# One attention-plus-experts layer: the routed experts in 71 blocks of 256 rows where there were 39 of 512, a position table built by products, and earlier or later transfer requests

## The chip, the cores and the metric

The kernel runs on 1 core of one Trainium2 chip. The metric is the device time in microseconds (us) of that core. Three runs of the kernel before gave 1374.67, 1375.78 and 1377.21 us, so the median is 1375.78 us. Less is better.

## The reference

The input x has 32 sequences of 256 tokens with 128 channels, 8192 tokens in all. The layer computes `x + attention(norm(x)) + experts(norm(x))`:

```python
xn = layernorm(x)
# attention, 16 heads of width 64, causal within a window of 128
Q, K, V = xn @ Wq + bq, xn @ Wk, xn @ Wv
R = xn @ Wr + br                                   # 10 position weights a head
extra  = einsum('bhtn,ntp->bhtp', R, D_ntT)        # D[n,t,p] = b_nd[n, t-p], 0 outside
logits = Q @ K^T / 8 + bias + extra                # bias is -1e9 where masked
A = softmax(logits) @ V;  attention = A @ Wproj + bproj
# experts, 8 of them, 128 -> 512 -> 128, two for each token
top2 = top_k(xn @ router_w^T, 2);  weight = softmax(top2 values)
y_e  = gelu(xn @ w1_e^T + b1_e) @ w2_e^T + b2_e
experts = sum over the token's two experts of weight * y_e
```

All inputs and outputs are float32.

## The kernel before

The program is written out by hand for five queues: TensorE (PE), VectorE (DVE), ScalarE (ACT), GpSimd (POOL) and SyncE (SP), which issues nearly all plain transfers in the order in which its code stands. Semaphores order them. It has four stages.

**Start.** x is loaded, normalised and turned (`norm_block`, `turn`, 16 blocks of 512 tokens, k = 0 to 15). The weights are centred and split into a high and a low part. The second expert weights w2 are loaded into `w2_raw`, turned on PE (`turn_w2`), copied out by ACT into `w2t` and stored to a table `w2_d` in HBM. Position terms come from a matrix `basis` of 120 rows by 512 columns, which holds the reversed table b_nd block-diagonally for 4 heads, three times over (high, low, high part); 12 transfers of 5 KB put it together, and every position unit multiplies the weights R of four heads (`rT`, brought into place by 6 transfers in `spread_weights`) with it (L1507). The result goes through `gst` to the HBM buffer `skew` and comes back with a shifted row pitch as `extra`. On SP the first read of `extra` waits until all of w2 is turned, since `extra` lies over `w2_raw` (semaphore `w2_psum`); the store of w2 to `w2_d` comes behind six such reads. DVE's first logits wait for that store (`w2_put`), as the routing's buffers lie over `w2t`.

**Sequences 0 to 17.** Attention, one sequence after another, four slots each (slot q = 4i + d), PE working on logits, values, transposes and outputs of several heads at a time. Beside it, in the same slots, DVE works out the routing in steps (`routing(q)`, q = 0 to 16), SP zeroes padding rows of the HBM buffer `x_place` (`zero_pads`, slots 14 to 16), and POOL scatters each normalised row to its two experts' places in `x_place` by indirect transfers.

**Experts.** The places are cut into blocks of 512 rows: 39 of them cover any split of 16384 rows over 8 experts. The last slots before the stage make the first requests (`first_rows`, all in slot 69). For every block b, PE turns its rows (`turn_x`, 4 transposes, L1452), multiplies block b by the first weights (`expert_in`, 12 products of 512 columns, L1441 to L1443, four hidden quarters), and then block b-1 by the second weights (`expert_out`, L1470, 16 float32 matmuls, 32 records of 128 columns). ACT casts the rows (`xb_hi`, L986) and applies gelu (L979), DVE makes the low part (`xb_lo`, L1353) and adds b2 (`yrow`, L1360), POOL splits the first weights (`split_weights`, L830 to L833).

SP's order for a block (`experts(b)`) is: the first weights of block b+2 (`first_weights`, 258 KB), the rows of block b+3 (`block_rows`), the second weights of block b (`second_weights`, 320 KB, into one of two buffers `w2b`, once `yrow` of block b-2 is made), and the store of block b-1 (`block_out`, once its `yrow` is made). The expert's number is read from the table `owner` by the engine itself (`value_load`) ahead of each weight request. `expert_out(b)` on PE waits for `w2b_in`.

**Sequences 18 to 31.** Attention again, with the gathered expert rows added and the output stored.

Of the kernel before, what the change touches and what calls it, by code (L numbers as in the profile page):

```python
# [37 lines left out]
def build(nc, X, Wq, bq, Wk, Wv, Wproj, bproj, Wr, br, b_nd, router_w, w1, b1, w2, b2, out):  # L38
# [13 lines left out]
    PLACES = (TOP * B * T - NX) // BANK + NX  # L52
    SURE = TOP * B * T // BANK
# [12 lines left out]
    with ctx:  # L66
# [73 lines left out]
        headT = sb("headT", [P, 2, T])  # L140
        xrow = sb("xrow", [P, XR, PER, E])
# [16 lines left out]
        xb_hi1 = sb("xb_hi1", [P, BANK], F32R)  # L158
        xb_lo1 = sb("xb_lo1", [P, BANK], F32R)
        top[0] = logit_at  # L160
        hid = sb("hid", [P, 2, FC, BANK])
        yrow = sb("yrow", [P, 2, PER, E])
# [3 lines left out]
        xb_hi0 = sb("xb_hi0", [P, BANK], F32R)  # L166
        xb_lo0 = sb("xb_lo0", [P, BANK], F32R)
# [36 lines left out]
        over_by = sb("over_by", [P, NX, BLOCKS])  # L204
# [4 lines left out]
        past = sb("past", [1, PLACES, NX])  # L209
        owner_f = sb("owner_f", [1, PLACES])  # L210
        num = sb("num", [P, PLACES])
        steps = sb("steps", [P, BLOCKS])
        assert top[0] <= weights_end, (top[0], weights_end)

# [8 lines left out]
        minus = sb("minus", [1, P])  # L223
        top[0] = probT_at
# [15 lines left out]
        wr_r = sb("wr_r", [P, H * NB])  # L240
        bT = sb("bT", [P, NB])
# [9 lines left out]
        x_place = nc.dram_tensor("x_place", [PLACES * BANK + BANK, E], F32)  # L251
        y_place = nc.dram_tensor("y_place", [PLACES * BANK, E], F32)
# [28 lines left out]
        basis_zero = sem("basis_zero")  # L281
        basis_in = sem("basis_in")
# [79 lines left out]
        XT_BANK, LGT_BANK, LG_BANK, W2_BANK = (4, 5), 6, 3, (0, 1, 2)  # L362
# [44 lines left out]
        spread_at, fetch_at = moves_from(4 * 4 + 1), moves_from(4 * HALF + 1)  # L407
# [30 lines left out]
        def _(sp):  # L438
# [20 lines left out]
            sp.dma_start(w2_raw[:, :, :], w2.rearrange("e h f -> h e f")).then_inc(w2_in, 16)  # L459
# [3 lines left out]


            sp.wait_ge(brev_split, 2)
            sp.wait_ge(basis_zero, 1)
# [51 lines left out]
            zeros = zero[:, :].unsqueeze(1).broadcast_to([P, PER, E])  # L518
            zero_v = x_place[:, :].rearrange("(n p r) e -> n p r e", p=P, r=PER)
# [5 lines left out]
            def zero_pads(experts_of):  # L525


                sp.wait_ge(owner_made, 1)
                for e in experts_of:
                    row = sp.value_load(pad_row[0:1, e:e + 1], min_val=0, max_val=PLACES * BANK)  # L530
                    sp.dma_start(x_place[bass.ds(row, BANK), :].rearrange("(p r) e -> p r e", r=PER), zeros).then_inc(zeroed, 16)
# [18 lines left out]
            def others(q):  # L550
# [9 lines left out]
                if 14 <= q < 17:  # L560
                    zero_pads(range(3 * (q - 14), min(3 * (q - 13), NX)))
# [6 lines left out]
            def sequence(i, more=True):  # L568
# [8 lines left out]
                if i == HALF - 1:  # L577
                    first_rows()
                positions(i, POSITIONS_OWN[2:])
                others(4 * i + 2)  # L580
                if more:
                    positions(i + 1, POSITIONS_AHEAD[:2])
                    others(4 * i + 3)
                    positions(i + 1, POSITIONS_AHEAD[2:])
# [19 lines left out]
            sp.wait_ge(basis_in, 3 * PER * 16)  # L604
            sp.wait_ge(zero_made, 1)

            def first_weights(b, u):
# [16 lines left out]
            def block_rows(b, v):  # L624
                wait_from(sp, xb_psum, b - (ROWS_AHEAD - 1))
                sp.dma_start(placed[:, v, :, :], xp_v[:, PER * b:PER * b + PER, :]).then_inc(rows_in[v], 16)

            def block_out(b, u):
                sp.wait_ge(y_made, b + 1)
                sp.dma_start(yp_v[:, PER * b:PER * b + PER, :], yrow[:, u, :, :]).then_inc(y_out[u], 16)  # L630
# [12 lines left out]
            def first_rows():  # L643

                for u in range(2):
                    sp.wait_ge(w_out[u], NX // 2 * 16)
                sp.wait_ge(biases_put, 32)
                sp.wait_ge(w2_put, 16)
                first_weights(0, 0)
                for n in range(XR):  # L650
                    sp.wait_ge(spread[n], TILES * TOP // XR * 16)
                for b in range(3):
                    block_rows(b, b)
                first_weights(1, 1)
                second_weights(0, 0)
# [25 lines left out]
        def _(pool):  # L681
# [11 lines left out]
            nc.gpsimd.memset(basis[:, :].bitcast(F32), 0.0).then_inc(basis_zero, 1)  # L693
# [60 lines left out]
            norm_block(10)  # L754
# [935 lines left out]
```

## Time and profile before

| what | value |
|---|---|
| median of three runs | 1375.78 us |
| the profiled execution, its own time | 1376.1 us |
| its span, first to last instruction | 1374.4 us |
| granted TensorE clock, mean | 0.984 of full |
| PE busy | 1314.0 us, 96% |
| DVE, ACT, POOL busy | 894.8, 946.2, 861.5 us |
| moved by DMA | 274.95 MB, mean 200 GB/s |
| packets under 512 B, under 2 KB, under 8 KB | 21180, 436839, 456424 of 456609 |

The profiled execution took 1.7 us more than its span and lies 0.3 us over the median. A busy share is an average over stages with different limits: PE is busy 96% of the span, and still waits in the start and between the second and third stage. Times in rows are from the start of the span. The columns of a timeline row are start, time taken, engine, source line, operation and tiles, count, and in brackets the idle time before it with what ended it; SPq is a transfer request on SP, and its time taken is that of the request, not of the transfer.

### The profile page before, as it was taken

What the parts mean: (1) busy time and instruction counts of PE and PEld (TensorE: products, weight loads), DVE (VectorE), ACT (ScalarE), POOL (GpSimd) and SP (SyncE); (2) the same over time, 40 slices, a digit from 0 to 9 for tenths busy, and PEclk for the clock granted to TensorE, in tenths of its full rate; (3) what the DMA queues carried; (4) which work ended last, traced back from release to release, by engine and by line L of the source; (5) the groups of instructions that cost most, each with busy time, mean ns of one, the idle gap of its engine ahead of it and who ended that gap; (6) DMA issues with size and microseconds to landing.
All of it is one profiled execution on the core that took longest, in us unless ns stands there. A gap on an engine that the chain in (4) does not pass through costs nothing. (4 is left out here: it accounts for less than half of the span.)

```text
span 1374.4 us, 34890 instructions
## 1 busy us (share of the span) xinstructions
PE 1314.0 (96%) x10589; PEld 1111.3 (81%) x10589; DVE 894.8 (65%) x3652; ACT 946.2 (69%) x2967; POOL 861.5 (63%) x1637
## 2 busy tenths in 40 slices
PE   4679998999999999998999999999999999999997
PEld 2468887888888888887899999988888888888885
DVE  5458886777777777776122222217888888888876
ACT  1567785877878787876544444448877777777784
POOL 5536655788787778884223232227777787787763
PEclk9889999999999999999999999999999999999999
DMA  8487777777777777777555555536777877777772
GB/s 264 117 241 227 232 212 225 213 219 229 215 217 223 211 220 218 233 209 206 153 166 166 165 164 164 164 108 178 222 209 206 230 207 225 209 220 218 219 204 75
DMA packets 456609, 274.95 MB, mean 200 GB/s; under 512 B 21180, under 2 KB 436839, under 8 KB 456424
## 3 DMA queue, kind: packets, MB, share of 16 engines
q1 hardware_dynamic: 448232, 255.92, 64.9%
q0 software_dynamic: 8192, 16.79, 4.0%
q8 instruction: 87, 1.43, 0.4%
q14 instruction: 98, 0.80, 0.2%
HBM read 124.19 MB, written 133.19 MB: 187 GB/s over the span
## 5 line engine op out<-in xcount | busy, mean ns | idle before, releaser
L928 ACT ACTIVATE prob<-logit,low 128x128 f32<-128x128 f32 x1024 | 401.3, 395 | 64.0 <-DVE low L1268 54.5
L1268 DVE CUSTOM_DVE_ANT_0 logit<-ps,extra 128x128 f32<-128x128 f32 x1024 | 255.1, 286 | 83.9 <-PE ps L1545 42.3
L797 POOL TENSOR_SCALAR prob<-prob,inv 128x128 f32<-128x128 f32 x512 | 187.6, 366 | 178.8 <-DVE inv L1285 178.1
L1545 PEld LDWEIGHTS ps<-qk 64*128 64x128 f32 x2048 | 166.9, 188 | 59.1 <-issue 47.3
L1545 PE MATMUL ps<-qk 64*128 64x256 f32 (+1 forms) x2048 | 203.1, 338 | 0.0
L1564 PE MATMUL ps<-probT,val 128*64 128x256 f32 (+1 forms) x2048 | 194.7, 332 | 3.5 <-DVE acc L1328 3.5
L1250 DVE TENSOR_TENSOR probT<-ps,keep 128x512 f32<-128x512 f32 x256 | 175.3, 685 | 31.5 <-PE ps L1532 29.0
L928 ACT ACTIVATION_READ_ACCUMULATOR prob<-logit,low 128x1 f32 x1024 | 193.3, 189 | 0.0
L799 POOL TENSOR_SCALAR prob<-prob,inv 128x128 f32<-128x128 f32 x512 | 186.9, 365 | 0.0
L918 ACT COPY qk<-ps 128x512 f32<-128x512 f32 x256 | 150.0, 586 | 41.0 <-PE ps L1545 28.2
L1564 PEld LDWEIGHTS ps<-probT,val 128*64 128x64 f32 x2048 | 127.0, 136 | 55.9 <-issue 2.1
L1441 PE MATMUL ps<-xq_hi,wqk_hi 128*128 128x256 f32 x512 | 166.6, 325 | 1.8 <-ACT qk L918 1.0
L1532 PE MATMUL ps<-ident,prob 128*128 128x128 f32 x1024 | 156.4, 275 | 2.4 <-POOL prob L799 1.9
L1360 DVE TENSOR_TENSOR yrow<-ps,w2b 128x512 f32<-128x512 f32 x39 | 27.0, 692 | 196.2 <-PE ps L1470 196.2
L778 POOL DMA_INDIRECT x_place<-xrow,place x128 | 128.7, 1005 | 34.7 <-issue 34.7
L1470 PEld LDWEIGHTS ps<-w2b,hid 128*128 128x128 f32 x1248 | 145.2, 192 | 3.4
L789 POOL DMA_INDIRECT yget<-y_place,place x128 | 126.2, 986 | 32.6 <-issue 32.6
L1278 DVE COPY gst<-ps 128x512 f32<-128x512 f32 x126 | 87.0, 691 | 90.4 <-PE ps L1507 90.4
L1443 PE MATMUL ps<-xq_hi,wqk_lo 128*128 128x256 f32 x512 | 145.5, 284 | 0.0
L1470 PE MATMUL ps<-w2b,hid 128*128 128x128 f32 x1248 | 145.4, 275 | 0.0
L1442 PE MATMUL ps<-xq_lo,wqk_hi 128*128 128x256 f32 x512 | 144.3, 282 | 0.0
L1532 PEld LDWEIGHTS ps<-ident,prob 128*128 128x128 f32 x1024 | 125.9, 141 | 22.3 <-POOL prob L799 6.5
(185 smaller groups left out, 2618.1 us busy)
## 6 DMA issues: line engine op xcount, KB each, us to landing
skew<-gst SPq DMA_DIRECT2D x384, 256.0 KB
extra<-skew SPq DMA_DIRECT2D x256, 256.0 KB, 3.5
w2b<-w_d SPq DMA_DIRECT2D x39, 320.0 KB, 3.4
rT<-r_hi SPq DMA_DIRECT2D x128, 80.0 KB
w1raw<-w_d SPq DMA_DIRECT2D x39, 258.0 KB, 2.8
placed<-x_place SPq DMA_DIRECT2D x39, 256.0 KB, 3.2
y_place<-yrow SPq DMA_DIRECT2D x39, 256.0 KB, 2.2
rT<-r_lo SPq DMA_DIRECT2D x64, 80.0 KB
```

What stands on the lines that cost most here:

```text
L797: nc.gpsimd.tensor_scalar(prob[:, h, 0:P], prob[:, h, 0:P], inv[:, h, 0:1], 1.0, ALU.mult, ALU.mult).then_inc(norm_made, 1)
L799: nc.gpsimd.tensor_scalar(prob[:, h, P:], prob[:, h, P:], inv[:, h, 1:2], 1.0, ALU.mult, ALU.mult).then_inc(norm_made, 1)
L918: nc.scalar.copy(qk[:, pair % 2, :, :].rearrange("p n k -> p (n k)"), ps[:, KEY_BANK, :]).then_inc(key_made, 1)
L928: ins = nc.scalar.activation(prob[:, h % PB, cols], logit[:, h % LB, cols], ACT.Exp, scale=-1.0, bias=low[:, h % LB, t:t + 1], accum_out=t ...
L1250: nc.vector.tensor_tensor(probT[:, h:h + 2, 0:2 * P], src, keep[:, 0:2 * P].unsqueeze(1).broadcast_to([P, 2, 2 * P]), ALU.mult)
L1268: ins = nc.vector.tensor_tensor_reduce(out=logit[:, h % LB, cols], in0=ps[:, b + n, cols], in1=extra[:, h, cols], scale=1.0, scalar=BIG, o ...
L1441: nc.tensor.matmul(dst, a_hi, b_hi, start=start, stop=False)
L1443: return nc.tensor.matmul(dst, a_lo, b_hi, start=False, stop=stop)
L1470: mm = nc.tensor.matmul(ps[:, Y_BANK[u], t * P:(t + 1) * P], hid[:, u, c, t * P:(t + 1) * P], w2b[:, u, c * P:(c + 1) * P], start=(c == 0) ...
L1532: mm = nc.tensor.transpose(ps[:, PT_BANK, a:a + P], prob[:, (2 * pair + n) % PB, k * P:(k + 1) * P], ident[:, :])
L1545: mm = nc.tensor.matmul(ps[:, S_BANK[pair % 2][n], cols], qk[rows, pair % 2, 0, q], qk[rows, pair % 2, 1, k], start=True, stop=True)
L1564: mm = nc.tensor.matmul(ps[DQ * n:DQ * n + DQ, HEAD_BANK, q], val[:, s, v:v + DQ], probT[:, hh % 4, p], start=(s == 0), stop=(s == 1), ski ...
```

## The change

Four parts.

1. **Blocks of 256 rows.** `ROWS = 256` takes the place of 512 in the expert stage: 71 places, of which 64 are sure to be full; a block has 2 transposes, 12 products of 256 columns and 8 matmuls in `expert_out` (16 records), a row transfer of 128 KB either way, and the same two weight transfers of 258 and 320 KB. Padding transfers are 128 KB each. `second_weights` takes the expert's number from the register that `first_weights` of the same block has read, two blocks earlier, and reads the table no more. Some buffers move to other addresses.
2. **`basis` by products.** POOL makes three small selection matrices; PE forms the rows (2 matmuls of 128 columns) and the group mask (1 of 4 columns) in one bank, DVE copies the mask and multiplies. The 12 transfers of 5 KB go.
3. **Transfers in another order at the start.** w2 is requested behind the six `rT` transfers instead of ahead of the `skew` fill. Position units run at k = 5 to 9 instead of 4 to 8, `turn_w2` at k = 7 to 10 instead of 5 to 8 over two banks instead of three; the first `keys` stand after k = 14; POOL's block 13 stands ahead of `wv_lo`.
4. **Slots.** The routing steps from q = 10 on stand one slot earlier, with that the padding (slots 13 to 15) and the scatter (from slot 16). `first_rows` is spread over slots 69, 70 and 71.

```diff
+    ROWS = BANK // 2
+    RT = ROWS // P
+    STEPS = B * T // ROWS
-    PLACES = (TOP * B * T - NX) // BANK + NX
-    SURE = TOP * B * T // BANK
+    PLACES = (TOP * B * T - NX) // ROWS + NX
+    SURE = TOP * B * T // ROWS
...
-        XT_BANK, LGT_BANK, LG_BANK, W2_BANK = (4, 5), 6, 3, (0, 1, 2)
+        XT_BANK, LGT_BANK, LG_BANK, W2_BANK, BASIS_BANK = (4, 6), 2, 3, (0, 1), 5
...
-        spread_at, fetch_at = moves_from(4 * 4 + 1), moves_from(4 * HALF + 1)
+        spread_at, fetch_at = moves_from(4 * 4), moves_from(4 * HALF + 1)
...
-            sp.dma_start(w2_raw[:, :, :], w2.rearrange("e h f -> h e f")).then_inc(w2_in, 16)
             sp.wait_ge(fill_made, 1)
...
-            for part, src in enumerate((brev_hi, brev_lo, brev_hi)):
-                for n in range(PER):
-                    row = (part * PER + n) * NB
-                    sp.dma_start(basis[row:row + NB, n * P:(n + 1) * P].bitcast(F32),
-                                 src[:, :].bitcast(F32)).then_inc(basis_in, 16)
...
-                if 14 <= q < 17:
-                    zero_pads(range(3 * (q - 14), min(3 * (q - 13), NX)))
+                if 13 <= q < 16:
+                    zero_pads(range(3 * (q - 13), min(3 * (q - 12), NX)))
...
             spread_weights(0)
+            sp.dma_start(w2_raw[:, :, :], w2.rearrange("e h f -> h e f")).then_inc(w2_in, 16)
...
             def first_weights(b, u):
 
                 wait_from(sp, w1_low, b - 1)
-                e = sp.value_load(owner[0:1, b:b + 1], min_val=0, max_val=NX - 1)
+                e = expert[b] = sp.value_load(owner[0:1, b:b + 1], min_val=0, max_val=NX - 1)
...
             def second_weights(b, u):
 
                 wait_from(sp, y_made, b - 1)
-                e = sp.value_load(owner[0:1, b:b + 1], min_val=0, max_val=NX - 1)
-                sp.dma_start(w2b[:, u, :], w2_d[bass.ds(e, 1), :, :].rearrange("a p c -> p (a c)")
+                sp.dma_start(w2b[:, u, :], w2_d[bass.ds(expert[b], 1), :, :].rearrange("a p c -> p (a c)")
...
-            def first_rows():
+            def first_rows(d):
+                if d == 1:
...
+                    for n in range(XR):
+                        sp.wait_ge(spread[n], TILES * TOP // XR * 16)
+                    first_weights(0, 0)
+                    block_rows(0, 0)
+                elif d == 2:
+                    block_rows(1, 1)
+                    second_weights(0, 0)
+                else:
+                    first_weights(1, 1)
+                    block_rows(2, 2)
...
+            dve.wait_ge(basis_psum, 1)
+            nc.vector.tensor_copy(group_of[:, :], ps[0:RS, BASIS_BANK, P:P + PER]).then_inc(basis_made, 1)
+            dve.wait_ge(basis_made, 1)
+            nc.vector.tensor_tensor(basis[:, :].rearrange("p (n j) -> p n j", n=PER),
+                                    ps[0:RS, BASIS_BANK, 0:P].unsqueeze(1).broadcast_to([RS, PER, P]),
+                                    group_of[:, :].unsqueeze(2).broadcast_to([RS, PER, P]), ALU.mult).then_inc(basis_made, 1)
...
+            pe.wait_ge(brev_split, 2)
+            pe.wait_ge(pick_made, 4)
+            nc.tensor.matmul(ps[0:RS, BASIS_BANK, 0:P], pick_hi[:, :, :].rearrange("p a b -> p (a b)"),
+                             brev_hi[:, :].bitcast(F32), start=True, stop=False)
...
-                if k - 3 < len(START):
-                    unit_taken(pe, k - 4)
-                    unit(k - 3)
-                if k == 5:
+                if 0 < k - 4 < len(START):
+                    unit_taken(pe, k - 5)
+                    unit(k - 4)
+                if k == 7:
                     pe.wait_ge(w2_in, 16)
...
-                if 5 <= k < 9:
-                    turn_w2(2 * (k - 5))
-                    turn_w2(2 * (k - 5) + 1)
+                if 7 <= k < 11:
+                    turn_w2(2 * (k - 7))
+                    turn_w2(2 * (k - 7) + 1)
```

The first place is PE's order within the expert stage, one block. `placed` are the rows that a block gets, `w1b` and `w2b` its two weights, `hid` the hidden quarters. Before:

```order
L1452 MATMUL ps<-ident,placed 128x128 [waits xb_low,rows_in3]
L1452 MATMUL ps<-ident,placed 128x128 x3
L1441 MATMUL ps<-xb_hi_100,w1b 128x512 [waits hid_made,xb_low,w1_low]
L1442 MATMUL ps<-xb_lo_101,w1b 128x512
...
L1470 MATMUL ps<-w2b,hid 128x128 [waits w2b_in1,hid_made]
L1470 MATMUL ps<-w2b,hid 128x128 x15
```

And after the change, the same block:

```order
L1487 MATMUL ps<-ident,placed 128x128 [waits xb_low,rows_in3]
L1487 MATMUL ps<-ident,placed 128x128
L1476 MATMUL ps<-xb_hi_100,w1b 128x256 [waits hid_made,xb_low,w1_low]
L1477 MATMUL ps<-xb_lo_101,w1b 128x256
...
L1505 MATMUL ps<-w2b,hid 128x128 [waits w2b_in1,hid_made]
L1505 MATMUL ps<-w2b,hid 128x128 x7
```

The order and the waits are the same; each block has half the columns and half the matmuls.

The second place is SP's order within the expert stage, from the store of one block on. `y_place` is the store, TENSOR_LOAD reads the expert's number, ISA rows are register arithmetic. Before:

```order
L630 DMA y_place<-yrow 128x4x128 [waits y_made]
L610 TENSOR_LOAD owner [waits w1_low]
L610 ISA x2
L611 ISA
L611 DMA w1raw<-w_d 128x516
L626 DMA placed<-x_place 128x4x128 [waits xb_psum]
L617 TENSOR_LOAD owner [waits y_made]
L617 ISA x2
L618 ISA
L618 DMA w2b<-w_d 128x640
```

And after the change:

```order
L638 DMA y_place<-yrow 128x2x128 [waits y_made]
L619 TENSOR_LOAD owner [waits w1_low]
L619 ISA x2
L620 ISA
L620 DMA w1raw<-w_d 128x516
L634 DMA placed<-x_place 128x2x128 [waits xb_psum]
L626 ISA [waits y_made]
L626 DMA w2b<-w_d 128x640
```

The read ahead of the w2b request is gone, so that request stands right behind the row request; the four transfers and their order are the same.

The third place is SP's order in the start. `w_raw` with eight pieces of 512 is w2, `skew<-fill` fills the skew buffer. Before:

```order
L456 DMA wv_r<-in_L_attn_Wv_dram 128x1024
L459 DMA w_raw<-in_L_ffn_w_dram 128x8x512
L461 DMA skew<-fill 128x16x128 [waits fill_made]
L470 DMA basis<-brev_hi 10x128 [waits basis_zero,brev_split]
L470 DMA basis<-brev_hi 10x128 x3
L470 DMA basis<-brev_lo 10x128 x4
L506 DMA rT_70<-r_hi 40x2x256 [waits r_low]
L506 DMA rT_70<-r_hi 40x2x256 x3
L506 DMA rT_70<-r_lo 40x2x256 x2
L589 DMA wproj<-in_L_attn_Wproj_dram 128x8x128
L478 DMA skew<-gst 128x4x128 [waits g_made0,filled]
L487 DMA extra<-skew 128x4x128 [waits skew_out0,w2_psum]
```

And after the change:

```order
L469 DMA wv_r<-in_L_attn_Wv_dram 128x1024
L473 DMA skew<-fill 128x16x128 [waits fill_made]
L509 DMA rT_70<-r_hi 40x2x256 [waits r_low]
L509 DMA rT_70<-r_hi 40x2x256 x3
L509 DMA rT_70<-r_lo 40x2x256 x2
L596 DMA w_raw<-in_L_ffn_w_dram 128x8x512
L597 DMA wproj<-in_L_attn_Wproj_dram 128x8x128
L481 DMA skew<-gst 128x4x128 [waits g_made0,filled]
L490 DMA extra<-skew 128x4x128 [waits skew_out0,w2_psum]
```

The `rT` requests have nothing ahead of them but the fill, and w2 stands behind them; what follows is as before.

## Rows read from the trace of the kernel before

**Rows 1.** Windows by stage: stretch, its us, then busy us of PE, PEld, DVE, ACT, POOL, clock, DMA share, GB/s

```profile
78.00:640.00 562.00, 554.04 (x4705) 466.22 (x4707) 439.92 (x1888) 440.40 (x1515) 411.26 (x799) 0.99 0.76 219
...
655.70:924.30 268.60, 267.77 (x1865) 245.48 (x1865) 53.16 (x78) 127.28 (x194) 76.08 (x114) 0.99 0.54 157
```

**Rows 2.** Timeline, PE, one block of the expert stage

```profile
763.41 0.60 PE L1452 MATMUL ps<-ident,placed 128*128 128x128 f32 x4
763.76 0.48 PE L1441 MATMUL ps<-xb_hi,w1b 128*128 128x512 f32 x1
...
766.63 3.73 PE L1470 MATMUL ps<-w2b,hid 128*128 128x128 f32 x32
...
770.20 0.60 PE L1452 MATMUL ps<-ident,placed 128*128 128x128 f32 x4
```

**Rows 3.** Views by tile: the yrow additions of the whole stage, count and first to last start

```profile
L1360 DVE TENSOR_TENSOR yrow<-ps,w2b x39: 691/692/692, 668.2 to 923.5; 128x512 f32<-128x512 f32 x39
```

**Rows 4.** Timeline, PE, products of 256 columns in sequence work

```profile
301.61 0.28 PE L1442 MATMUL ps<-xq_lo,wqk_hi 128*128 128x256 f32 x1
...
302.21 0.39 PE L1507 MATMUL ps<-basis,rT 120*128 120x512 f32 x1
```

**Rows 5.** Timeline, DVE, SP and POOL, the same block as Rows 2

```profile
763.61 0.69 DVE L1360 TENSOR_TENSOR yrow<-ps,w2b 128x512 f32<-128x512 f32 x1 [5.09 <-PE ps L1470]
764.33 0.37 SPq L630 DMA_DIRECT2D y_place<-yrow  x1
765.46 0.36 SPq L611 DMA_DIRECT2D w1raw<-w_d  x1
765.86 0.43 SPq L626 DMA_DIRECT2D placed<-x_place  x1
767.06 0.35 SPq L618 DMA_DIRECT2D w2b<-w_d  x1
768.21 0.19 POOL L830 COPY b1b<-w1raw 128x4 f32<-128x4 f32 x1 [4.46 <-DMA w1raw<-w_d]
```

**Rows 6.** View of line 1252: a DVE operation that reads 256 columns of PSUM

```profile
L1252 DVE TENSOR_TENSOR probT<-ps,keep x256: 411/414/416, 90.3 to 1364.6; 128x256 f32<-128x256 f32 x128
```

**Rows 7.** View of the tile w2b in the expert stage: request to landing

```profile
DMA to landing us min/median/max: 2.7/3.4/4.8
```

**Rows 8.** The page's transfers: the load of w2, KB and us to landing

```profile
w_raw<-in_L_ffn_w_dram SPq DMA_DIRECT2D x1, 2048.0 KB, 11.6
```

**Rows 9.** Timelines of the start: SP, PE and DVE

```profile
37.69 3.29 SPq L506 DMA_DIRECT2D rT<-r_hi  x4
...
48.31 1.91 PE L1435 MATMUL ps<-ident,w_raw 128*128 128x128 f32 x8
...
54.38 1.04 PE L1435 MATMUL ps<-ident,w_raw 128*128 128x128 f32 x8
55.45 0.37 SPq L487 DMA_DIRECT2D extra<-skew  x1
...
78.05 0.29 DVE L1268 CUSTOM_DVE_ANT_0 logit<-ps,extra 128x128 f32<-128x128 f32 x1 [9.41 <-DMA w_d<-w2t]
```

**Rows 10.** Timelines ahead of the expert stage: SP and PE

```profile
629.77 0.37 SPq L611 DMA_DIRECT2D w1raw<-w_d  x1
...
634.50 0.36 SPq L618 DMA_DIRECT2D w2b<-w_d  x1
...
645.89 0.79 PE L1507 MATMUL ps<-basis,rT 120*128 120x512 f32 x1 [3.54 <-DVE gst L1278]
...
655.74 0.76 PE L1441 MATMUL ps<-xb_hi,w1b 128*128 128x512 f32 x1 [3.80 <-DVE xb_lo L1353]
```

**Rows 11.** Timeline, PE: two keys groups of the start, the second after a short idle time

```profile
70.31 0.36 PE L1441 MATMUL ps<-xq_hi,wqk_hi 128*128 128x256 f32 x1 [0.77 <-ACT qk L918]
70.51 0.28 PE L1442 MATMUL ps<-xq_lo,wqk_hi 128*128 128x256 f32 x1
70.63 0.28 PE L1443 MATMUL ps<-xq_hi,wqk_lo 128*128 128x256 f32 x1
```

More of the change, by code:

```diff
@@ L140, in build @@
         headT = sb("headT", [P, 2, T])
+        xrow_at = top[0]
         xrow = sb("xrow", [P, XR, PER, E])
@@ L223, in build @@
         minus = sb("minus", [1, P])
+        pick_hi = sb("pick_hi", [NB, RS // NB, NB])
+        pick_lo = sb("pick_lo", [NB, RS // NB, NB])
+        group = sb("group", [PER, 3, PER, NB])
+        assert top[0] <= probT_at
         top[0] = probT_at
@@ L583, in sequence @@
                     others(4 * i + 3)
+                    if i == HALF - 1:
+                        first_rows(3)
                     positions(i + 1, POSITIONS_AHEAD[2:])
@@ L640, in experts @@
                     block_out(b - 1, 1 - u)
-            def first_rows():
[L645 to L655, printed above, removed]
+            def first_rows(d):
+                if d == 1:
+                    for u in range(2):
+                        sp.wait_ge(w_out[u], NX // 2 * 16)
+                    sp.wait_ge(biases_put, 32)
+                    sp.wait_ge(w2_put, 16)
+                    for n in range(XR):
[8 more added lines that the diff above has]
+                    block_rows(2, 2)
             for i in range(HALF):
@@ L692, in _ @@
             nc.gpsimd.memset(fill[:, :], -NEG).then_inc(fill_made, 1)
-            nc.gpsimd.memset(basis[:, :].bitcast(F32), 0.0).then_inc(basis_zero, 1)
+            for t in (pick_hi, pick_lo):
+                nc.gpsimd.memset(t[:, :, :], 0.0).then_inc(pick_zero, 1)
+            nc.gpsimd.memset(group[:, :, :, :], 0.0).then_inc(pick_zero, 1)
+            pool.wait_ge(pick_zero, 3)
+            nc.gpsimd.affine_select(out=pick_hi[:, :, :], in_=pick_hi[:, :, :], compare_op=ALU.not_equal, fill=1.0, base=0,
+                                    pattern=[[0, RS // NB], [-1, NB]], channel_multiplier=1).then_inc(pick_zero, 1)
+            nc.gpsimd.affine_select(out=pick_lo[:, :, :], in_=pick_lo[:, :, :], compare_op=ALU.not_equal, fill=1.0, base=0,
+                                    pattern=[[0, RS // NB], [-1, NB]], channel_multiplier=1).then_inc(pick_zero, 1)
+            nc.gpsimd.affine_select(out=group[:, :, :, :], in_=group[:, :, :, :], compare_op=ALU.not_equal, fill=1.0, base=0,
+                                    pattern=[[0, 3], [-1, PER], [0, NB]], channel_multiplier=1).then_inc(pick_made, 1)
+            pool.wait_ge(pick_zero, 5)
+            nc.gpsimd.memset(pick_hi[:, PER:2 * PER, :], 0.0).then_inc(pick_made, 1)
+            nc.gpsimd.memset(pick_lo[:, 0:PER, :], 0.0).then_inc(pick_made, 1)
+            nc.gpsimd.memset(pick_lo[:, 2 * PER:, :], 0.0).then_inc(pick_made, 1)
             nc.gpsimd.memset(zero[:, :], 0.0).then_inc(zero_made, 1)
@@ L1450, in turn_x @@
                 wait_from(pe, xb_low, b - 1)
-                for t in range(PER):
+                for t in range(RT):
                     mm = nc.tensor.transpose(ps[:, XB_BANK[v % 2], t * P:(t + 1) * P], placed[:, v, t, :], ident[:, :])
@@ L1467, in expert_out @@
                 wait_from(pe, y_made, b - 1)
-                for t in range(PER):
+                for t in range(RT):
                     for c in range(FC):
@@ L1607, in _ @@
             column_sums(WR_MEAN_BANK, wr_r[:, :], br_row[:, :])
+            pe.wait_ge(brev_split, 2)
+            pe.wait_ge(pick_made, 4)
+            nc.tensor.matmul(ps[0:RS, BASIS_BANK, 0:P], pick_hi[:, :, :].rearrange("p a b -> p (a b)"),
+                             brev_hi[:, :].bitcast(F32), start=True, stop=False)
+            nc.tensor.matmul(ps[0:RS, BASIS_BANK, 0:P], pick_lo[:, :, :].rearrange("p a b -> p (a b)"),
+                             brev_lo[:, :].bitcast(F32), start=False, stop=True)
+            nc.tensor.matmul(ps[0:RS, BASIS_BANK, P:P + PER], group[:, :, :, :].rearrange("p a b c -> p (a b c)"),
+                             ident[0:PER, 0:PER], start=True, stop=True).then_inc(basis_psum, 1)
             turn(0)
```

119 lines of the change are left out of this document (63 added, 56 removed).

## The prediction, made before the changed kernel ran

> **What bounds the kernel now.** I read the windows by stage first [rows 1]. In the attention stretch from 78 to 640 us PE is busy 554.0 of 562.0 us, and in the expert stage 267.8 of 268.6 us. So each matmul record saved there is worth its own time as long as PE stays fed, and each wait put ahead of PE costs its whole length. POOL, ACT and DVE are busy 76, 127 and 53 us of the expert stage: none of them is near. The timeline of one block shows its period: the turning of rows starts at 763.41 and again at 770.20, 6.8 us later [rows 2]; of that the 32 records of `expert_out` take 3.57 us (766.63 to 770.20), so 0.112 us each, the 12 products of 512 columns 2.87 us (763.76 to 766.63), the four transposes 0.35 us. The view of `yrow` gives all blocks at once: 39 of them, first 668.2, last 923.5, so 255.3 us for 38 steps [rows 3].
>
> **Part 1, blocks of 256 rows.** This is the term that decides. PE first. Products of 256 columns start 0.12 us apart (301.61 to 302.21 are five of them) [rows 4], against 2.87/12 = 0.24 for 512. A block costs PE 0.2 (two transposes) + 1.5 (12 products, the first a little slow) + 16 x 0.112 = 1.79, in sum 3.5 us. 71 x 3.5 = 249 against 39 x 6.8 = 265: PE alone gains, because the padding shrinks from 39 x 512 = 19968 rows to 71 x 256 = 18176.
>
> Now what a block needs besides. It still takes both weights, 258 + 320 KB, and 128 KB of rows each way: 834 KB, or 0.85 MB, in a period that has halved. The stage moved 157 GB/s at a DMA share of 0.54, and attention 219 GB/s at 0.76 [rows 1]; full engines would give 219/0.76 = 288 GB/s, so transfers alone allow 0.85 MB/288 = 3.0 us. Throughput does not forbid 3.5 us, but the queue would be 84% full.
>
> The loop that I expect to bind is the one of `w2b`. Its buffer has two halves; the request for block b waits for `yrow` of block b-2, and stands on SP behind that block's store, the read of the expert's number, the first weights and the rows. I go round it from the end of `expert_out(b-2)`, called E (763.41 in the rows):
> - E to the store request: `yrow` starts at 0.20 (763.61), takes 0.69, and SP issues at 764.33, 0.92 after E [rows 5]. With 256 columns a like DVE operation takes 0.414 instead of 0.692 [rows 6], so 0.64.
> - store to first weights, read of the number included: 1.13 (764.33 to 765.46), unchanged.
> - first weights to rows 0.40, rows to w2b: before 1.20 (765.86 to 767.06), of which 0.43 is the row request and 0.77 the second read, now gone; a register operation is left, say 0.48. Together 0.88.
> - request to landing: 2.7 least, 3.4 median, 4.8 most [rows 7]. The request comes 0.7 us sooner behind the others, so it finds more queue; the rows ahead of it are half as long. These pull against each other and I keep the median, 3.4.
> - landing to the first matmul 0.07, and `expert_out(b)` 1.79.
>
> The sum is 0.64 + 1.13 + 0.88 + 3.4 + 0.07 + 1.79 = 7.91 us for two blocks, so 3.96 us a block, over PE's 3.5. Before, the same loop had room: 767.06 + 3.4 = 770.5, and the matmuls that need it stand 10 us after E, at 773.4. So PE would sit idle about 0.45 us in each block. 70 steps of 3.96 are 277.2 us against 255.3 for the 38 of before: **+21.9 us**. The bounds: PE alone, 70 x 3.5 = 245, -10.3; landing 4.1, between median and longest, T = 4.3, 301, +46, which I think too far, since long landings were rare.
>
> Filling the stage gets shorter: from the first product (655.74 [rows 10]) to the first `yrow` (668.2 [rows 3]) are 12.5 us. It holds two blocks of products and one `expert_out`; with 256 rows that is 1.5 to 2.9 (the first runs at a low clock: 0.76 us for a record that takes 0.48 in the later block) + 1.7 + 1.79 + 0.2, about 5.8: **-6.7 us** (5.9 to 7.3).
>
> The other loops hold. `w1raw` lands 2.75 after its request (768.21) and POOL's split takes 2.1 us more, so first weights asked for at E + 1.77 are ready at E + 6.6 and needed at E + 2T + 0.2 = 8.1. ACT has four gelus and a cast, half as wide; the page's 127 us over 39 blocks are 3.3 a block, 2.2 with half the columns at most. SP's four requests and one read take about 2.4 us of a period. A page rule on transfers gives another number, and its own rival, below.
>
> **Part 2 and 3, the start.** The 12 small transfers hold SP until the `rT` requests at 37.69 [rows 9]; without them these go out when the low part of R is made, near 31.7, and take 4.9 us of SP. PE's position units get their data some 6 us sooner, but they don't end the start. DVE's first logits do, at 78.05, released by the store of w2 [rows 9]. That store stands behind six reads of `extra`, the first of which went at 55.45, when w2 was turned (48.31 to 55.4). From 55.45 to 78.05 are 22.6 us that the change leaves. What moves is the end of turning. w2 is now asked for at 36.6. It took 11.6 us among other loads [rows 8], so 48.2 at the latest; its 2.1 MB at 288 GB/s take 7.3, so 43.9 at the earliest; I take 46.4. Turning then takes the 7 us it took, and ends at 53.1 instead of 55.4: **-2.3 us** (0 to -4.5). `basis` itself costs PE three matmuls and DVE two operations, some 2.3 us with their waits, in a stretch where both wait for loads; hidden. If that cover is gone, +2.
>
> **Part 4, slots.** The routing's operations grow (512 elements instead of 128, 568 instead of 312), about 1.3 us of DVE in all, in slots where PE is the one that ends; I count 0, at most +1. Padding of 128 KB instead of 256 KB is 0 to -1. `first_rows` is worth more. All its requests went out between 629.77 and 634.9, 1.6 MB at once ahead of the position transfers, and PE then waited 3.54 us for `gst` and 3.80 for the first rows [rows 10]; between them it ran at the low clock. Spread over three slots and 0.4 MB less, I expect the first wait to shrink to 1 or none and half of the second to stay: **-4.5 us** (-2 to -6).
>
> **Sum.** -2.3 - 4.5 - 6.7 + 21.9 = +8.4 us on the profiled execution's 1376.1, so 1384.5; that execution lies 0.3 over the median, so 1384.
>
> **Rivals.**
> (a) The w2b transfer lands sooner, and the change is faster. Place: the same loop. At the shortest landing seen, 2.7 [rows 7], T = 7.21/2 = 3.6, 252 us, and the total is 1376.1 - 3.3 - 13.5 = 1359. It decides from T = 3.84 downwards, which is a landing of 3.16: there the steady stage costs 13.5 more and the three other gains pay for it. For it: single blocks of before show it. Against: these are the ones with little ahead of the request, and now three requests stand close ahead of each. The Trainium skill, in "DMA: Bandwidth & Descriptors", section "Anatomy of one DMA — SWDGE (gpsimd) path", gives a transfer a fixed 2.0 us and its bytes at 436 GB/s: 2.75 us for w2b, an estimate by that page, so T = 3.63 and a total of 1361. By that rule; the trace's median of 3.4 disagrees with it, as the fit is for one transfer by itself.
> (b) PE binds after all, T = 3.5: 1376.1 - 10.3 - 13.5 = 1352. For it speaks only that PE has bound so far.
> (c) The gains and the loss cancel, T from 3.80 to 3.88.
> (d) The short waits in each block bring the clock down to its lower level. Before, a stall of 3.54 us was followed by products at the low rate [rows 10], but one of 0.77 us was not: the next products stand 0.12 apart [rows 11]. My waits are 0.45 long. Were it so throughout, a block would take 7 us of PE and the total go by 1600. The Trainium skill, in "TensorE: Matmul & The Clock Gate", section "HAM oscillation — how this bites in real kernels", describes a kernel whose transfer waits make each group start at the lower clock; by that rule (d), the trace so far speaks for the higher level.
>
> **How the numbers follow.** The forecast (T over 3.88) 0.57, (a) 0.25, (c) 0.12, (b) 0.04, (d) 0.02. A difference under 0.2%, 2.8 us, can't be told from none. Faster is (a) and (b), 0.29; the same (c), 0.12; slower 0.59. The likeliest case alone spans T = 3.88 to 4.1 and the other terms' bounds, 1377 to 1398. Downwards the range takes in T = 3.7, 1366, and half of what lies below: 1364 to 1398.
>
> **What would show it.** `w2b` waits ahead of L1505: PE idle by about 0.4 us a block, ended by the transfer, `yrow` steps near 3.96, the stage's clock at 1.0, DMA share over 0.7. Steps near 3.5 with no idle time refute it. The start: first logits near 75.7 us. Ahead of the experts: a stall under 1 us where 3.54 stood. Wrong in another way would be a wait on `w1_low` or on the rows.

## The result, and the profile after

The changed kernel takes 1415.1 us (median; 1413.5 to 1424.0), the kernel before 1375.9 us measured beside it. The ratio is 1.0294, with a 95% interval of 1.0273 to 1.0314: slower by 39 us, where 8 were forecast and 1398 was the upper end of the range. The profiled execution took 1413.65 us, its span is 1411.5.

Windows of the changed kernel by stage, columns as in [rows 1]: the sequences of the first half, the way into the expert stage, its filling, its steady part, and the rest.

```profile
73.40:623.10 549.70, 541.89 (x4613) 455.15 (x4614) 435.68 (x1860) 432.31 (x1491) 407.17 (x786) 0.99 0.76 217
623.10:646.20 23.10, 15.20 (x128) 12.07 (x128) 12.75 (x55) 13.69 (x48) 9.56 (x22) 0.89 0.82 228
646.20:653.60 7.40, 7.38 (x45) 7.38 (x45) 0.63 (x2) 4.80 (x10) 3.09 (x6) 0.66 0.65 187
653.60:959.80 306.20, 253.74 (x2084) 246.06 (x2082) 58.59 (x139) 133.77 (x344) 137.57 (x205) 0.98 0.66 191
959.80:1411.50 451.70, 439.48 (x3757) 366.90 (x3757) 360.34 (x1534) 344.13 (x1187) 330.89 (x646) 0.99 0.71 200
```

PE was busy 267.8 of 268.6 us in the expert stage of before [rows 1]; now it is idle for 52.5 of 306.2. No other engine is near its limit, and the DMA share is 0.66, less than attention's 0.76. So neither an engine nor the transfers' bandwidth is full. What is left is a closed loop: a request waits for a buffer, the buffer for PE, and PE for what the request brings. The stage marks of the two traces, each difference with its forecast:

| stretch | before | after | difference | forecast |
|---|---|---|---|---|
| span start to first logits | 78.0 | 73.4 | -4.6 | -2.3 |
| first logits to first request for weights | 551.7 | 549.7 | -2.0 | 0 |
| that request to the first expert product | 25.9 | 23.1 | -2.8 | -4.5 |
| first product to first `yrow` | 12.5 | 7.4 | -5.1 | -6.7 |
| first to last `yrow` | 255.3 | 306.2 | **+50.9** | +21.9 |
| last `yrow` to the end | 450.8 | 451.7 | +0.9 | 0 |
| sum | 1374.4 | 1411.5 | +37.1 | +8.4 |

(Rounding makes the sums differ by 0.2.) One row holds the whole miss; the misses of the others cancel. The views by tile of `yrow` and `w2b` that answer to [rows 3] and [rows 7], and what PE waited for from 645 to 960 us (total, times, longest):

```profile
L1393 DVE TENSOR_TENSOR yrow<-ps,w2b x71: 423/424/427, 653.6 to 959.8; 128x256 f32<-128x256 f32 x71
```

```profile
DMA to landing us min/median/max: 2.7/3.7/4.8
```

```profile
PE ps L1505 <- issue: 26.3, 14, 2.8
PE ps L1505 <- ACT hid L1004: 26.0, 24, 1.6
PE ps L1476 <- DVE xb_lo L1386: 6.7, 1, 6.7
```

306.2/70 = 4.37 us a block, which is called the step below. All waits in the blocks stand ahead of L1505, `expert_out`, 52.3 us in 38 places. The releasers named are not the real ones: ACT's `hid` had long been made, and "issue" names nothing. That it is the `w2b` transfer is seen from its landing: in all 38 places the first matmul starts 0.09 us after the trace has `w2b` landed. SP's requests, then PE's groups of the same blocks; this is one round of the loop that ends in one of the longest steps:

```profile
740.34 0.35 SPq L626 DMA_DIRECT2D w2b<-w_d  x1
743.56 0.37 SPq L638 DMA_DIRECT2D y_place<-yrow  x1
744.71 0.36 SPq L620 DMA_DIRECT2D w1raw<-w_d  x1
745.40 0.37 SPq L634 DMA_DIRECT2D placed<-x_place  x1
745.98 1.47 SPq L626 DMA_DIRECT2D w2b<-w_d  x1
747.49 0.44 SPq L638 DMA_DIRECT2D y_place<-yrow  x1
```

```profile
741.04 2.02 PE L1505 MATMUL ps<-w2b,hid 128*128 128x128 f32 x16 [1.71 <-issue]
742.90 0.38 PE L1487 MATMUL ps<-ident,placed 128*128 128x128 f32 x2
...
744.50 1.95 PE L1505 MATMUL ps<-w2b,hid 128*128 128x128 f32 x16
746.28 0.38 PE L1487 MATMUL ps<-ident,placed 128*128 128x128 f32 x2
...
747.81 0.28 PE L1478 MATMUL ps<-xb_hi,w1b 128*128 128x256 f32 x1
750.34 3.62 PE L1505 MATMUL ps<-w2b,hid 128*128 128x128 f32 x16 [2.25 <-issue]
753.79 0.38 PE L1487 MATMUL ps<-ident,placed 128*128 128x128 f32 x2
```

`expert_out` ends at 742.90; the store goes at 743.56 (+0.66), the first weights at 744.71 (+1.15), the rows at 745.40 (+0.69), `w2b` at 745.98 (+0.58), and PE takes it up at 750.34 (+4.36). The last step is long partly because this request alone took SP 1.47 us, where most take 0.35. Blocks come in pairs: the `w2b` asked for at 740.34 was there when PE came to it at 744.50, the next one was not. Here one thing more is seen: after the wait of 2.25 us the 16 matmuls took 3.45 us (750.34 to 753.79), where those at 741.04 took 1.86, up to the next instruction's start in both. The windows from 747.9, 750.3 and, for comparison, 739 us:

```profile
747.90:750.30 2.40, 0.19 (x2) 0.00 (x0) 0.00 (x0) 0.81 (x3) 1.48 (x3) 0.99 0.81 223
750.30:754.00 3.70, 3.67 (x19) 3.70 (x19) 0.01 (x1) 0.00 (x0) 1.69 (x4) 0.54 0.59 179
739.00:744.00 5.00, 3.29 (x29) 3.12 (x29) 0.70 (x2) 1.57 (x5) 2.81 (x5) 1.00 0.71 220
```

The granted clock was 0.54, about the lower level (1.2 GHz), for those 16 matmuls, right after this one wait. So the block cost twice: the wait, and the slow matmuls behind it.

The start, SP then PE, PE's last `turn_w2`, and DVE's first logits, which answer to [rows 9]:

```profile
31.65 3.49 SPq L509 DMA_DIRECT2D rT<-r_hi  x4
35.19 1.58 SPq L509 DMA_DIRECT2D rT<-r_lo  x2
36.81 0.49 SPq L596 DMA_DIRECT2D w_raw<-in_L_ffn_w_dram  x1
53.12 0.37 SPq L490 DMA_DIRECT2D extra<-skew  x1
```

```profile
45.35 1.94 PE L1470 MATMUL ps<-ident,w_raw 128*128 128x128 f32 x8
...
51.95 1.15 PE L1470 MATMUL ps<-ident,w_raw 128*128 128x128 f32 x8
```

```profile
73.43 0.29 DVE L1301 CUSTOM_DVE_ANT_0 logit<-ps,extra 128x128 f32<-128x128 f32 x1 [10.29 <-DMA w_d<-w2t]
```

And the way into the experts, PE, which answers to [rows 10]:

```profile
646.22 0.55 PE L1476 MATMUL ps<-xb_hi,w1b 128*128 128x256 f32 x1 [6.71 <-DVE xb_lo L1386]
...
648.92 0.63 PE L1487 MATMUL ps<-ident,placed 128*128 128x128 f32 x2
```

### The profile page after: what moved, and what is told of

Same layout as the page of the kernel before. It is cut to its first block and busy times, and to the rows that moved or that the text cites. A ratio compares the mean times of both kernels' runs of the same rounds, so it can differ in the third digit from the quotient of the medians.

```text
span 1411.5 us, 36230 instructions
## 1 busy us (share of the span) xinstructions
PE 1303.4 (92%) x10853; PEld 1115.9 (79%) x10853; DVE 903.9 (64%) x3718; ACT 956.1 (68%) x3127; POOL 927.7 (66%) x1741
## 5 line engine op out<-in xcount | busy, mean ns | idle before, releaser
L1505 PE MATMUL ps<-w2b,hid 128*128 128x128 f32 x1136 | 146.0, 283 | 52.4 <-issue 26.3
L1505 PEld LDWEIGHTS ps<-w2b,hid 128*128 128x128 f32 x1136 | 136.2, 196 | 59.9 <-ACT hid L1004 32.8
L1393 DVE TENSOR_TENSOR yrow<-ps,w2b 128x256 f32<-128x256 f32 x71 | 30.1, 424 | 236.2 <-PE ps L1505 236.2
```

The source lines that it names most:

```text
L1505: mm = nc.tensor.matmul(ps[:, Y_BANK[u], t * P:(t + 1) * P], hid[:, u, c, t * P:(t + 1) * P], w2b[:, u, c * P:(c + 1) * P], start=(c == 0) ...
```

## The experiments

The theory after the result (A): PE waits for `w2b` in a closed loop of `yrow` made, store, first weights, rows, `w2b`, landing, `expert_out`, and the loop is only longer than forecast. Rivals: (B) the transfers are simply full at this block size; (C) the loss lies in the other parts (start, slots); (D) the clock. Each time is given against the kernel before on the same chip (1377.7 us in the first four experiments, 1377.0 in the last four). Beside the changed kernel it took 1375.9, so a difference between an experiment and the changed kernel is uncertain by 1 to 2 us.

**1. All of the change but the small blocks.** Blocks of 512 rows put back.

```diff
-    ROWS = BANK // 2
+    ROWS = BANK
```

> The changed kernel with blocks of 512 rows in 39 places again, so parts 2 to 4 of the change alone. Theory: the block size costs all of the loss and the rest gains. The spans of the changed kernel show its first request for the experts 6.7 us sooner than before (623.10 against 629.77) and its first expert product 9.5 us sooner (646.22 against 655.74); with 512 rows the shorter filling is lost and the yrow steps are 6.8 again: 1376 - 9.5 = 1366.5 us, 1363 to 1370. Rival, that the three parts do nothing by themselves and 256 rows made the entry shorter: 1374 to 1376.

Measured 1375.9, ratio 0.9985 (0.9969 to 1.0). `yrow` steps are back at 6.72 us:

```profile
L1393 DVE TENSOR_TENSOR yrow<-ps,w2b x39: 690/691/692, 668.9 to 924.3; 128x512 f32<-128x512 f32 x39
```

So the small blocks cost 39 us and the other parts together are worth 2, not the 9 that I expected: a miss. The traced execution took 1380.3, the slowest of ten. In it the first logits came at 75.6 (before 78.0) and the first request at 630.4 (before 629.8), and 11.5 us of waiting stood ahead of the first product; experiment 7, with the same start, had its first request at 626.9. So these marks differ between executions, and only the medians tell what the other parts are worth. (C) falls.

**2. One link of the loop made longer.** The second read of the expert's number put back ahead of `w2b`.

```diff
                 wait_from(sp, y_made, b - 1)
-                sp.dma_start(w2b[:, u, :], w2_d[bass.ds(expert[b], 1), :, :]...
+                e = sp.value_load(owner[0:1, b:b + 1], min_val=0, max_val=NX - 1)
+                sp.dma_start(w2b[:, u, :], w2_d[bass.ds(e, 1), :, :]...
```

> The changed kernel with the second read of the expert's number put back ahead of each w2b request, 0.77 us of SP less the 0.1 of the register operation that it replaces. Loop theory (each half of w2b goes round in two periods, and every part of the round adds): 2T grows by 0.6 to 0.7, T from 4.37 to 4.70, the total by 70 x 0.33 = 23 us to 1437, less where the later request finds less queue ahead (at least 1425). Transfer theory (the 16 engines can't move 0.85 MB in less than 4.37 us): SP has spare time, so no change, 1415. PE theory: no change.

Measured 1429.8, ratio 1.0383 (1.0363 to 1.0404), 14.7 us more than the changed kernel, somewhat less than the 23 expected and over the least of 1425. The link from store to `w2b` request grew by 0.58 us for two blocks, which alone would be 0.29 x 70 = 20; the mean landing got 0.25 shorter, as the request came later behind the others, and two blocks took 9.21 us in place of 8.87. A link on no loop would have cost nothing: (A) stands, and (B), by which SP had time to spare, doesn't explain it.

**3. The link of the queue order.** `w2b` is asked for ahead of the first weights and the rows.

```diff
+                if b > 0:
+                    second_weights(b, u)
                 if b + 2 < PLACES:
                     first_weights(b + 2, u)
                 if b + 3 < PLACES:
                     block_rows(b + 3, (v + 3) % ROWS_AHEAD)
                 if b > 0:
-                    second_weights(b, u)
                     block_out(b - 1, 1 - u)
```

> The changed kernel with SP's order within a block turned: second weights first, then first weights, rows, and the store. All transfers and buffers are the same. Loop theory: the first weights' request with its read (1.13 after the store's, of which about 0.5 stays) and the rows' (0.40), and the transfers of both, leave the round: 2T = 0.65 + 0.5 + 3.0 + 1.86 = 6.0, less than PE's 2 x 3.5, so PE binds: T = 3.5 to 3.6 and the total 1415 - 70 x 0.8 = 1359 (1355 to 1366). Transfer theory: the bytes in a period are the same, T stays at 4.3, 1412 to 1416. In between, if the queue at 3.5 us a block is nearly full: T = 3.8 to 4.0, 1378 to 1392.

Measured 1385.8, ratio 1.0062 (1.0041 to 1.0082): 29 us back, not 56. The step is 3.97 us. The number is that of the case in between, whose reason was a nearly full queue; the waits show another. PE hardly waits ahead of `expert_out` any more (0.8 us in two places), but ahead of the products, for POOL's split of the first weights (PE's waits, 660 to 900 us):

```profile
PE ps L1477 <- POOL w1b L859: 22.9, 28, 1.4
PE ps L1488 <- DMA placed<-x_place: 1.6, 3, 0.6
```

So there is a second loop just behind the first: the first weights into `w1raw`, which I had cleared with 1.5 us to spare, lost that: their request went 0.74 us later behind the store (1.88 in place of 1.14), it landed 0.55 later on the mean (3.67 in place of 3.12), and the blocks that need it came sooner.

**4. A third `w2b` buffer.** The request for block b+1 goes where that for block b stood; everywhere `w2b` and its semaphores are taken by b % 3. (`placed` is cut to the size it needs.)

```diff
-        w2b = sb("w2b", [P, 2, ROW2])
+        w2b = sb("w2b", [P, 3, ROW2])
...
-                wait_from(sp, y_made, b - 1)
-                sp.dma_start(w2b[:, u, :], ...
+                wait_from(sp, y_made, b - 2)
+                sp.dma_start(w2b[:, b % 3, :], ...
...
+                if b + 1 < PLACES:
+                    second_weights(b + 1, 1 - u)
```

> The changed kernel with three buffers for w2b, each request one block earlier and at the same place of SP's order. Loop theory: one round has three periods, 8.7/3 = 2.9, so PE binds: T = 3.5 to 3.6, total 1359 (1355 to 1366), as with the request put first. Transfer theory: 1412 to 1416. If this one is fast and the one with w2b first is not, it is the latency of a single transfer at a full queue that counts; if both are equal, the round alone.

Measured 1371.5, ratio 0.9946 (0.9913 to 0.998): 44 us back, not the 56 expected. The median step is 3.43 us, the mean 3.74. What is left is again the second loop:

```profile
PE ps L1478 <- POOL w1b L860: 16.6, 20, 1.3
PE ps L1489 <- DMA placed<-x_place: 0.4, 2, 0.2
```

**5. Less ahead of `w2b` in the queue.** From block 2 on only 128 of the 516 columns of the first weights are transferred, 194 KB less a block, so the experts' values are not computed.

```diff
-                sp.dma_start(w1raw[:, u, :], w1_d[bass.ds(e, 1), :, :]...
+                cols = RAW1 if b < 2 else FF // 4
+                sp.dma_start(w1raw[:, u, 0:cols], w1_d[bass.ds(e, 1), :, 0:cols]...
```

> The changed kernel with only the first 128 of 516 columns of the first weights asked for from block 2 on (64 KB instead of 258 KB); the rest of the buffer keeps what it held, so the expert part of the output is not computed. SP's requests, waits and all other transfers are as they were. Theory of the queue ahead (from its request to its landing, the second weights' transfer waits for the bytes asked for just before it): about 0.9 us of queue goes out of the round of two blocks, so T falls from 4.37 by 0.4 to 3.9 to 4.0, the total by 26 to 30 us to 1387, at most down to 1375. Rival, that a transfer of this size takes 3.7 us to land whatever stands ahead of it: T stays 4.3, 1410 to 1416.

Measured 1401.0, ratio 1.0176 (1.0156 to 1.0195), step 4.13 us: 14 us back where 26 to 30 were expected, a miss, and yet clear of the rival's 1410 to 1416. So the bytes ahead of `w2b` count, about half as much as I thought. `w2b`'s landing, then the window from 660 to 900 us:

```profile
DMA to landing us min/median/max: 2.6/3.1/5.1
```

```profile
660.00:900.00 240.00, 206.44 (x1710) 200.06 (x1710) 48.45 (x114) 110.78 (x286) 115.60 (x172) 0.99 0.54 157
```

With a quarter of the first weights the median falls from 3.7 to 3.1, mean 3.77 to 3.32, and two blocks take 8.38 in place of 8.87 us. This kernel moved 157 GB/s at a share of 0.54, no more than the expert stage of before [rows 1], and still its steady part took (4.13 - 3.42) x 70 = 50 us more than experiment 6 will show PE to need: the length of the loop holds it, not the bytes.

**6. Both loops opened.** Experiment 4, and a third `w1raw` buffer, asked for one block earlier.

```diff
-        w1raw = sb("w1raw", [P, 2, RAW1])
+        w1raw = sb("w1raw", [P, 3, RAW1])
...
-                wait_from(sp, w1_low, b - 1)
+                wait_from(sp, w1_low, b - 2)
...
-                if b + 2 < PLACES:
-                    first_weights(b + 2, u)
+                if b == 0:
+                    first_weights(2, 0)
+                if b + 3 < PLACES:
+                    first_weights(b + 3, 1 - u)
```

> The kernel with three buffers for w2b, which waits for the split first weights (37 us of PE waits at POOL's L860 there), now with three buffers for the first weights too, each asked for a block earlier. Loop theory: the second round, first weights' request 1.8 after the end of a block, landing 3.6, split 2.1, needed two periods on, was what held T at 3.74; with three periods it is 2.5 and PE binds: T = 3.5 to 3.6 and the total 1371.5 - 70 x 0.2 = 1357 (1352 to 1362). Transfer theory: 0.85 MB in 3.5 us would be 243 GB/s, more than any long stretch has shown (219); if the engines are the limit, T stays at 3.7 and the total at 1368 to 1372.

Measured **1349.75 us** (1348.2 to 1351.2), ratio 0.9804 (0.9786 to 0.9823): faster than both kernels, and a little below the 1352 to 1362 expected. The window from 660 to 900 us of this kernel, then of the changed one, then `yrow` and PE's waits in this one:

```profile
660.00:900.00 240.00, 239.15 (x2087) 237.59 (x2087) 59.22 (x144) 133.50 (x342) 139.71 (x210) 1.00 0.84 241
```

```profile
660.00:900.00 240.00, 199.29 (x1640) 193.57 (x1641) 46.05 (x109) 105.05 (x270) 109.08 (x165) 0.98 0.68 196
```

```profile
L1397 DVE TENSOR_TENSOR yrow<-ps,w2b x71: 424/425/426, 656.6 to 895.8; 128x256 f32<-128x256 f32 x71
```

```profile
PE ps L1480 <- DVE yrow L1397: 0.5, 1, 0.5
PE ps L1491 <- DMA placed<-x_place: 0.2, 1, 0.2
```

PE is full again, a step is 239.2/70 = 3.42 us, the clock 1.00. The transfers carry 241 GB/s, and `w2b` takes a median of 4.0 us to land, more than in the changed kernel, which no longer matters. This refutes (B) directly and gives PE's floor, which the forecast had at 3.5.

**7. and 8. The slots of the first requests.** All of them in slot 69 again, with blocks of 512 rows (7) and of 256 (8); the edit is the same for both.

```diff
+                    first_weights(0, 0)
                     for n in range(XR):
                         sp.wait_ge(spread[n], TILES * TOP // XR * 16)
-                    first_weights(0, 0)
-                    block_rows(0, 0)
-                elif d == 2:
-                    block_rows(1, 1)
-                    second_weights(0, 0)
-                else:
+                    for b in range(3):
+                        block_rows(b, b)
                     first_weights(1, 1)
-                    block_rows(2, 2)
+                    second_weights(0, 0)
```

> Blocks of 512 rows and the first requests of the experts all in slot 69 again, so of the change only the start (basis by products, r ahead of w2) and the routing one slot earlier. The kernel with 512 rows and three slots took 1375.9 us, though its first logits came 2.4 us sooner than before (75.6 against 78.0): from the first request to the first expert product it took 27.3 us instead of 25.9. Theory (the spreading costs rather than gives at 512 rows, since every request stands ahead of position transfers that the first cast waits for): 1373.5, 1371 to 1375. Rival (the spreading does nothing, the start's gain is lost in the attention stretch): 1375 to 1377.

Measured 1374.2, ratio 0.9981 (0.9966 to 0.9995), beside 1375.9 for experiment 1.

> The changed kernel with all first requests in slot 69, the rest as it is. From the first request to the first product the changed kernel took 23.1 us, before it 25.9, with twice the rows' bytes. My prediction gave the spreading most of 4.5 us; by that 1419 us. If the smaller row transfers are what made the stretch shorter, and the spreading is worth nothing, 1414 to 1416.

Measured 1414.9, ratio 1.0272 (1.0254 to 1.0291), beside 1415.1. By my prediction's price for the spreading it would have been 1419. Spreading the requests over three slots is worth nothing that can be told, at either block size. In (7) 1374.2 lies in the range of the theory that spreading costs, but 1.7 us between two medians, whose ratios have overlapping intervals, doesn't show it.

## Why the prediction was wrong, step by step

**PE alone: right.** Forecast 3.5 us a block, measured 3.42 once nothing waits (experiment 6).

**Which loop binds: right.** `w2b`, ahead of `expert_out`, with PE idle in most blocks and no other engine near. The sign came from this.

**The length of the loop: the step that failed.** The loop's terms were mis-sized, the landing of `w2b` above all: it was put at 3.4 us and measured 3.79. The terms of [rows 5, 7] against their means over the middle blocks (5 to 65), in us for two blocks; the end of `expert_out` is the start of PE's next instruction, as in the prediction:

| term | forecast | after | with a quarter of the first weights |
|---|---|---|---|
| `expert_out` end to store request | 0.64 | 0.68 | 0.70 |
| store to `w2b` request | 2.01 | 2.22 | 2.19 |
| `w2b` request to its first matmul | 3.47 | 4.06 | 3.63 |
| `expert_out` | 1.79 | 1.90 | 1.86 |
| two blocks | 7.91 | 8.87 | 8.38 |

0.96 us for two blocks is 0.48 x 70 = 34 us in the middle of the stage; the whole stage, whose ends are a little quicker, shows 306.2 - 277.2 = 29. Over half of it is the third term. I had kept the median landing of before, 3.4 (the mean of its middle blocks is 3.53), on the argument that an earlier request and shorter rows pull against each other. The traces of six kernels tell the two apart. Mean landing of `w2b` over the middle blocks, in us, one execution each:

| | number read again: `w2b` asked for 1.2 us behind the rows | not read again: 0.65 us behind the rows |
|---|---|---|
| blocks of 512 | 3.53 (before) | 3.84 (experiment 1), 3.80 (experiment 7) |
| blocks of 256 | 3.54 (experiment 2) | 3.79 (changed kernel), 3.85 (experiment 8) |

The lines of the views of `w2b` in experiments 1 and 2, over all their blocks:

```profile
DMA to landing us min/median/max: 3.0/3.8/6.5
```

```profile
DMA to landing us min/median/max: 2.9/3.5/4.3
```

A request that goes 0.6 us sooner lands 0.25 to 0.3 later behind its start, at either block size; halving the rows together with the period changed nothing that can be told. So about half of what the missing second read gave the loop came back as a longer landing, and the forecast had counted all of it. How much the bytes ahead of the request weigh is seen in experiment 5, where 194 KB less took 0.45 us off the mean landing. The rest of the term, 0.27 us where I had 0.07, is `w2b` there before PE, in the blocks that do not wait.

The second term's 0.21 lies on SP, nearly all of it between the rows' request and that for `w2b`: 0.66 on the mean where I had 0.48 (from the store to the first weights 1.14, from there to the rows 0.42, both as forecast). Single `w2b` requests take up to 1.68 us where before the longest took 0.63. What holds up such a request is not shown, and stays open. The 0.11 of `expert_out` is for the most part the four slow blocks of the clock, below.

The other way to count gives the same: 70 steps at PE's floor of 3.42 are 239, PE's waits 52, the modelled end of the record ahead of each wait some 6 (38 x 0.16), and `expert_out`, slower by 0.08 us after most waits and by 0.3 to 1.7 after four of them, some 7; in sum 304, an estimate. The forecast had 245 and 32.

The Trainium skill, in "DMA: Bandwidth & Descriptors", section "Anatomy of one DMA — SWDGE (gpsimd) path", gives a transfer that GpSimd issues 2.0 us and its bytes at 436 GB/s; for `w2b`, which SP asks for, that is an estimate of 2.75 us by that page. Rival (a) built on the shortest landing, with this rule beside it. It fell: 2.7 was again only the least of 71 landings, and not even with three quarters of the first weights gone did the median come below 3.1.

**The clock: a rival that came true in four blocks.** This is (D). After waits of up to 2.05 us `expert_out` took 1.75 us from first to last start; after the four of 2.12, 2.25, 2.54 and 2.77 it took 2.77, 3.33, 2.64 and 2.01. That is 4 us of the 39. My waits were forecast at 0.45 in each block; they came as 1 to 2 us in every other one, so a few were long enough. The Trainium skill, in "TensorE: Matmul & The Clock Gate", section "HAM oscillation — how this bites in real kernels", describes groups that each start at the lower clock after transfer waits; the trace has it in these four, while the other 34 waits left the clock where it was.

**The start: right where it was worked out, and more behind it.** w2 was asked for at 36.81 (forecast 36.6), taken up by PE at 45.35 (46.4), turned in 7.75 us where 7 were forecast, and its first `extra` read at 53.12 (55.45 before), -2.3. That this is the forecast number is in part luck: 46.4 + 7 is 53.4 and not 53.1, and the earlier start made up for the slower turning. The other -2.3 came between there and the first logits, in the reads and stores of [rows 9], which I had taken as unchanged. In the traces of the changed kernel and the eight experiments, all with the new start, the first logits stand between 70.5 and 75.6 (before 78.0) and the first request for weights between 622.5 and 630.4 (before 629.8). So the start gains, by an amount that differs between executions, and with the rest of the other parts it comes to 2 or 3 us of the median (experiments 1 and 7).

**The entry: forecast -4.5, measured -2.8.** The stall of 3.54 us for `gst` went, but the two waits of [rows 10], 7.34 together, became one of 6.71 behind the turned rows, as ACT's cast of the rows now stood behind a position transfer (ACT's row of the waits):

```profile
ACT xb_hi L1011 <- DMA skew<-gst: 6.0, 1, 6.0
```

Moving the requests was worth nothing (experiments 7 and 8). From the first request to the first product it took 27.3 us with three slots and 25.7 with one at 512 rows, 23.1 and 23.5 at 256, and 25.9 before: what shortened the entry was the smaller blocks, and the -4.5 had been put on the wrong cause.

**The filling: forecast -6.7, measured -5.1.** Behind the wait of 6.71 us both first blocks ran their products 0.21 us apart, where later ones stand 0.12 apart; the granted clock over the window was 0.66. The forecast had only the first block slow.

**The steps I held as free**: the other loops. In the changed kernel itself no wait for `w1b` shows (it is split 1.1 us or more before its first product, in the middle blocks), but this loop stood so close behind that experiment 3 got half of what it should have. "The other loops hold" was right for this kernel and would have been wrong for any mending of it.

## What to carry to other kernels

When a period is halved, list every closed loop of request, landing, use and release, and divide each by the number of buffers in it: a landing time and a row of queue requests don't shrink with the period, and with two buffers they can set it. Price the landing by what will stand ahead of the request, by the mean and not the median, and don't count all of what an earlier request gains: of 0.6 us, 0.25 to 0.3 came back here as landing. If the result is a loop and not bandwidth, a third buffer on it, and on the loop next behind, is worth more than the other order of requests that was tried: 65 us of 1415 against 29.

## What the runs showed of the hardware that I had not expected

- The transfers carried 241 GB/s at a share of 0.84 beside a full PE; the median landing under that load was 4.0 us for 320 KB, only 0.6 more than the 3.4 at 157 GB/s [rows 1, 7].
- `expert_out` ran at a lower granted clock (0.54 to 0.83 in windows over the four blocks) after the waits of 2.12 us and more, and not after those of 2.05 and less, in the trace of the changed kernel. In that of experiment 8 the two don't part so: after waits of 1.84 and 1.90 us it took 2.39 and 2.31, after 2.00 and 2.10 the usual 1.75. So the length of one wait alone does not decide it.
- A request on SP usually takes 0.35 us but in a few cases 1.0 to 2.3 (2.28 in experiment 4), with no wait shown; each such case stretches the loop it is in.
- The landing of a transfer, counted from its request, depends on how close the request stands behind others. The edit of experiment 2 moves that alone: 1.23 us behind the rows' request the mean landing of `w2b` was 3.54 us, 0.66 us behind it 3.79.
